# Expert weight blocks of 64 KB in place of 96 KB

## The edit

The weight block of an expert was 128 partitions of 64 + 128 numbers: the first weights, and beside them the second weights written twice, once for each half of the partitions. It now has 64 + 64: beside the first weights, partitions 0 to 63 hold the first 64 output columns of the second weights, partitions 64 to 127 the other 64. Each page's gated product, 64 partitions of 128, is therefore needed on both halves. The results of up now all lie on partitions 0 to 63, 512 columns; tanh runs on 64 x 512 in place of 128 x 256, and the gate is two operations, one for each half of e_h. Down makes two products of 64 columns for each page in place of one of 128, and the copy out of PSUM is rearranged to match.

```diff
--- before.py
+++ after.py
@@ -257,10 +257,10 @@
             c_bc = [sb(f"c_bc{i}", [P, SEQ]) for i in range(C_RING)]
             stack.pop()
         xs = [sb(f"xs{i}", [P, QUAD, DM]) for i in range(X_RING)]
-        ws = [sb(f"ws{i}", [P, QUAD, INTER + DM]) for i in range(W_RING)]
+        ws = [sb(f"ws{i}", [P, QUAD, P]) for i in range(W_RING)]
         xs_cm = [sb(f"xs_cm{i}", [P, QUAD * P]) for i in range(2)]
-        e_th = [sb(f"e_th{i}", [P, QUAD // 2 * P]) for i in range(2)]
-        e_h = [sb(f"e_h{i}", [P, QUAD // 2 * P]) for i in range(2)]
+        e_th = [sb(f"e_th{i}", [INTER, QUAD * P]) for i in range(2)]
+        e_h = [sb(f"e_h{i}", [P, QUAD * P]) for i in range(2)]
         e_out = [sb(f"e_out{i}", [P, QUAD, DM]) for i in range(R_RING)]
         got = [sb(f"got{i}", [P, TOPK, DM]) for i in range(G_RING)]
         o_tm = [sb(f"o_tm{i}", [P, TILES, DM]) for i in range(2)]
@@ -323,8 +323,9 @@
         counted, map_done, map_mm, map_out = sig("counted"), sig("map_done"), sig("map_mm"), sig("map_out")
         xs_in = [sig(f"xs_in{k}", 16) for k in range(X_RING)]
         ws_in = [sig(f"ws_in{k}", 16 * QUAD) for k in range(W_RING)]
-        xT_mm, xT_done, up_mm, eth_done, eh_done, down_e, eo_done = (
-            sig(n) for n in ("xT_mm", "xT_done", "up_mm", "eth_done", "eh_done", "down_e", "eo_done"))
+        xT_mm, xT_done, up_mm, eth_done, down_e, eo_done = (
+            sig(n) for n in ("xT_mm", "xT_done", "up_mm", "eth_done", "down_e", "eo_done"))
+        eh_done = sig("eh_done", 2)
         eo_out = [sig(f"eo_out{k}", 16) for k in range(R_RING)]
         got_in = [sig(f"got_in{k}", 16 * TOPK) for k in range(G_RING)]
         taken = sig("taken", TOPK)
@@ -771,21 +772,21 @@
                 pe.wait_ge(xT_done.sem, q + 1)
                 pe.wait_ge(ws_in[q % W_RING].sem, ws_in[q % W_RING].by(q // W_RING))
                 if q >= 2:
-                    pe.wait_ge(eh_done.sem, q - 1)
+                    pe.wait_ge(eh_done.sem, eh_done.by(q - 2))
                 for i in range(QUAD):
-                    half, at = i % 2 * INTER, i // 2 * P
-                    done = nc.tensor.matmul(u_bank[q % 2][half:half + INTER, at:at + P], ws[q % W_RING][:, i, 0:INTER],
+                    done = nc.tensor.matmul(u_bank[q % 2][0:INTER, i * P:(i + 1) * P], ws[q % W_RING][:, i, 0:INTER],
                                             xs_cm[q % 2][:, i * P:(i + 1) * P], start=True, stop=True)
                 done.then_inc(up_mm.sem, 1)
 
             def down(q):
-                pe.wait_ge(eh_done.sem, q + 1)
                 if q >= 2:
                     pe.wait_ge(eo_done.sem, q - 1)
-                for i in range(QUAD):
-                    half, at, to = i % 2 * INTER, i // 2 * P, i % 2 * 512 + i // 2 * P
-                    done = nc.tensor.matmul(r_bank[q % 2][:, to:to + P], e_h[q % 2][half:half + INTER, at:at + P],
-                                            ws[q % W_RING][half:half + INTER, i, INTER:], start=True, stop=True)
+                for k in range(2):
+                    pe.wait_ge(eh_done.sem, eh_done.by(q, k + 1))
+                    for i in range(QUAD):
+                        half, to = k * INTER, k * 512 + i * INTER
+                        done = nc.tensor.matmul(r_bank[q % 2][:, to:to + INTER], e_h[q % 2][half:half + INTER, i * P:(i + 1) * P],
+                                                ws[q % W_RING][half:half + INTER, i, INTER:], start=True, stop=True)
                 done.then_inc(down_e.sem, 1)
 
             pe.wait_ge(map_out.sem, 1)
@@ -938,9 +939,9 @@
                 act.wait_ge(down_e.sem, q + 1)
                 if q >= R_RING:
                     act.wait_ge(eo_out[q % R_RING].sem, eo_out[q % R_RING].by(q // R_RING - 1))
-                nc.scalar.activation(e_out[q % R_RING][:, :, :].rearrange("p (i k) d -> p k i d", k=2),
-                                     r_bank[q % 2][:, :].rearrange("p (k s) -> p k s", k=2)[:, :, 0:2 * P]
-                                     .rearrange("p k (i d) -> p k i d", i=2), ACT.Copy).then_inc(eo_done.sem, 1)
+                nc.scalar.activation(e_out[q % R_RING][:, :, :].rearrange("p i (k d) -> p k i d", k=2),
+                                     r_bank[q % 2][:, :].rearrange("p (k s) -> p k s", k=2)[:, :, 0:QUAD * INTER]
+                                     .rearrange("p k (i d) -> p k i d", i=QUAD), ACT.Copy).then_inc(eo_done.sem, 1)
                 act.wait_ge(eo_done.sem, q + 1)
                 act.dma_start(quad_of(ys_dram, q), e_out[q % R_RING][:, :, :]).then_inc(eo_out[q % R_RING].sem, 16)
 
@@ -968,8 +969,8 @@
                     take_x(q + 1)
                 act.wait_ge(up_mm.sem, q + 1)
                 if q >= 2:
-                    act.wait_ge(eh_done.sem, q - 1)
-                nc.scalar.activation(e_th[q % 2][:, :], u_bank[q % 2][:, 0:2 * P], ACT.Tanh, scale=0.5).then_inc(eth_done.sem, 1)
+                    act.wait_ge(eh_done.sem, eh_done.by(q - 2))
+                nc.scalar.activation(e_th[q % 2][:, :], u_bank[q % 2][0:INTER, :], ACT.Tanh, scale=0.5).then_inc(eth_done.sem, 1)
                 if q:
                     store_quad(q - 1)
                 for r in range(rows):
@@ -1307,7 +1308,9 @@
                 dve.wait_ge(eth_done.sem, q + 1)
                 if q >= 2:
                     dve.wait_ge(down_e.sem, q - 1)
-                gated_by(e_th[q % 2][:, :], u_bank[q % 2][:, 0:2 * P], e_h[q % 2][:, :]).then_inc(eh_done.sem, 1)
+                for k in range(2):
+                    gated_by(e_th[q % 2][:, :], u_bank[q % 2][0:INTER, :], e_h[q % 2][k * INTER:(k + 1) * INTER, :])\
+                        .then_inc(eh_done.sem, 1)
                 for i in range(rows * TILES):
                     if q < quads - 1 and SUM_AT[i] == q:
                         sum_tile(i)
@@ -1330,7 +1333,8 @@
 
 
     down = i["ffn_w_down"].transpose(0, 2, 1)
-    expert_w = np.concatenate([i["ffn_w_gate"].transpose(0, 2, 1), np.concatenate([down, down], 1)], 2)
+    expert_w = np.concatenate([i["ffn_w_gate"].transpose(0, 2, 1),
+                               np.concatenate([down[:, :, :DM // 2], down[:, :, DM // 2:]], 1)], 2)
 
     cols = np.zeros((P, 9), np.float32)
     for at, name in ((0, "attn_conv_b"), (2, "attn_dt_proj_b"), (4, "attn_D_skip"), (6, "attn_input_ln_w"),
```

## The computation

```python
top_w, top_idx = jax.lax.top_k(probs, TOP_K)        # TOP_K 8 of NUM_EXPERTS 160
...
h1 = jax.nn.silu(jnp.einsum('th,eih->eti', x, w_gate))   # w_gate [160, 64, 128]
h1w = h1 * combine.T[:, :, None]
routed = jnp.einsum('eti,ehi->th', h1w, w_down)          # w_down [160, 128, 64]
```

## Baseline

| | |
|---|---|
| time, median of 3 runs | 1636.64 us (1632.15 to 1640.22) |
| the profiled execution | 1633.29 us, span 1631.5 us |
| busy: TensorE, VectorE, GpSimd, ScalarE | 60%, 59%, 55%, 30% of the span |
| first load of tokens on the chain of waits to last down | about 1113 to 1441 us |
| gates in 1140 to 1260 us, in 1260 to 1440 us | 41, 55 |
| gathers issued before 1440 us, of 256 | 117 |
| granted clock by stretches of 20 us in the loop | 0.69 to 1.00 |
| issue of a store, of a load on ScalarE's queue | 0.37, 0.52 us |

### One profiled run, no edit

One profiled execution on the slowest core, in us unless ns is written; L12 is line 12 of the kernel. 1 busy time (PEld: TensorE's weight loads), 2 busy tenths in 40 slices (PEclk: granted clock), 3 DMA queues, 4 the chain that ended last, 5 costly groups with the idle time before them and its releaser, 6 DMA issues.

```text
span 1631.5 us, 14821 instructions
## 1 busy us (share of the span) xinstructions
PE 978.1 (60%) x4133; PEld 499.3 (31%) x4133; DVE 958.9 (59%) x1587; ACT 489.4 (30%) x963; POOL 892.7 (55%) x803
## 2 busy tenths in 40 slices
PE   3386976785885785785786874614766766620000
PEld 1132442342341342342342432303544544410000
DVE  2379689688788788788788885340111233342333
ACT  1334323323332332433423420102445444410000
POOL 1146342674675675675675866452000766677775
PEclk9588877887777887887887877656999878965555
DMA  2489611112112112111111211036999999952221
GB/s 80 136 246 294 186 49 39 52 58 64 57 51 66 60 52 65 60 54 64 58 57 55 84 50 34 33 92 174 311 308 339 338 328 325 335 146 64 64 64 49
DMA packets 277795, 205.60 MB, mean 126 GB/s; under 512 B 23369, under 2 KB 250698, under 8 KB 277714
## 3 DMA queue, kind: packets, MB, share of 16 engines
q1 hardware_dynamic: 141602, 109.04, 22.6%
q10 hardware_dynamic: 118832, 59.42, 12.4%
q0 software_dynamic: 17280, 36.21, 7.1%
HBM read 128.80 MB, written 75.78 MB: 125 GB/s over the span
## 4 chain that ended last, share of the span: by engine, by line
DVE 28%; PE 26%; DMA 14%; POOL 12%; issue 11%; ACT 8%; ACTq 1%; POOLq 0%; DVEq 0%
DMA xs<-slot_in 13%; POOL got L587 8%; DVE state L1029 7%; DVE dbx L1020 4%; PE y L622 4%; POOL slot_in L507 3%; DVE h_tm L1002 2%; PE t L712 2%; PE t L722 2%; PE t L723 2%; PE t L702 2%; PE t L690 2%; ACT da L823 1%; PE f_bank L596 1%; PE t L777 1%
## 5 line engine op out<-in xcount | busy, mean ns | idle before, releaser
L491 POOL TENSOR_TENSOR rd<-state,c_bc 128x1024 f32<-128x1024 f32 x128 | 301.8, 2359 | 191.3 <-issue 92.1
L587 POOL DMA_INDIRECT got<-slot_out,idx x256 | 246.5, 963 | 253.4 <-DMA slot_out<-e_out 153.1
L622 PE MATMUL y<-rd,ident 128*128 128x512 f32 x512 | 308.8, 735 | 3.9 <-POOL rd L491 3.9
L1029 DVE TENSOR_TENSOR_SCAN state<-da,dbx 128x1024 f32<-128x1024 f32 x128 | 291.9, 2281 | 16.3 <-ACT da L823 13.8
L507 POOL DMA_INDIRECT slot_in<-h_tm,idx x256 | 256.4, 1002 | 82.2 <-issue 63.2
L823 ACT ACTIVATE da<-dt,a_neg 128x511 f32<-128x511 f32 x256 | 175.9, 712 | 181.2 <-DVE state L1029 97.5
L986 DVE SCALAR_TENSOR_TENSOR e_h<-e_th,t 128x256 f32<-128x256 f32 x104 | 43.8, 421 | 275.5 <-ACT e_th L972 260.2
L1020 DVE TENSOR_TENSOR dbx<-dtx,b_bank 128x1024 f32<-128x1024 f32 x128 | 156.7, 1225 | 76.2 <-PE b_bank L604 72.5
L622 PEld LDWEIGHTS y<-rd,ident 128*128 128x128 f32 x512 | 104.9, 223 | 131.7 <-issue 120.6
L604 PE MATMUL b_bank<-b_cm,pick 48*128 48x512 bf16 x128 | 58.2, 455 | 101.1 <-DVE dbx L1020 92.0
L596 PE MATMUL b_bank<-ident,xs 128*128 128x128 f32 x208 | 38.2, 312 | 85.0 <-DMA xs<-slot_in 85.0
(11 more groups left out here) (222 smaller groups left out, 1603.1 us busy)
## 6 DMA issues: line engine op xcount, KB each, us to landing
ws<-in_expert_w SPq DMA_DIRECT2D x416, 96.0 KB
c_bc<-c_rows SPq DMA_DIRECT2D x128, 256.0 KB, 3.2
slot_in<-zero SPq DMA_DIRECT2D x52, 512.0 KB, 5.9
xs<-slot_in ACTq DMA_DIRECT2D x104, 256.0 KB, 5.6
slot_out<-e_out ACTq DMA_DIRECT2D x104, 256.0 KB, 4.4
slot_in<-h_tm,idx POOLq DMA_INDIRECT x256, 2.3
got<-slot_out,idx POOLq DMA_INDIRECT x256
x_tm<-in_x SPq DMA_DIRECT2D x8, 256.0 KB, 4.9
```

Source lines behind the costliest of these rows:

```text
L491: nc.gpsimd.tensor_tensor(rd[g % RD_RING][:, :, :], state[g % STATE_RING][:, :, :], c_bc[g % C_RING][:, :].rearrange("p (o s) -> p o s", o ...
L587: nc.gpsimd.indirect_dma_start(out=got[i % G_RING][:, j, :], out_offset=None, in_=ys_dram[0:quads_before(r) * QUAD * P, :], in_offset=bass ...
L622: done = nc.tensor.matmul(y_v[:, h, :], ident[:, :], rd[g % RD_RING][:, h, :], start=False, stop=g % NS == NS - 1)
L1029: nc.vector.tensor_tensor_scan(state[g % STATE_RING][:, :, :].rearrange("p h s -> p (h s)"), da[g % DA_RING][:, :, :].rearrange("p h s -> ...
```

## On the chip

The kernel now needs 2.0% more time.

The changed kernel takes 1665.91 us (median of 4 runs, 1662.78 to 1678.20), the kernel before 1634.74 us in the same comparison: ratio 1.020, 95% interval 1.014 to 1.026. It is slower, by 1.4 to 2.6%.

The account below looks back on a forecast made before the run. The prediction took the DMA engines to bound the expert stage: 43 us saved if DMA stayed the bound, shrunk by a 2.7 us quad floor and about 3.1 us where sums run to 19 us, giving 1618 us, range 1596 to 1643.

Parts of the forecast that it names:

- A packet's cost goes by bytes, up to 43 us if DMA stays the bound: Weights' DMA queue in the expert stage: 512 smaller packets save 0.42 us a quad, 43 us over 104 quads.
- the 19 us that the prediction kept for the whole change: Expert loop: gain left after the added work, 0.2 x 50 + 0.17 x 54 = 19 us.
- Down's weight loads take 1.04 us at full clock, and the quad's floor is near 2.7 us, set by ScalarE: Expert quad: sixteen loads take 1.04 against 0.52 us; ScalarE's 1.8 us activations and 0.9 us issues set the floor.
- TensorE was busy for under four fifths of every 20 us: Expert stage before the change: TensorE, ScalarE, VectorE and GpSimd each under four fifths busy, so DMA engines bind.
- The longer gates make VectorE late once in four quads, by some 1.5 us: Quads where sums run: 8 x 0.353 us of sums plus 1.36 us of gates leave about 3.1 us a quad.
- All of it reaches the end, since about 140 gathers stay behind the loop: After the expert loop: about 140 of 256 gathers remain whatever its speed, so the whole 19 us gain counts.
- Slower if, at the lower granted clock, TensorE exceeds 4 us a quad: 1655 us: TensorE in the expert loop: a third of the quads lose 1 us, giving 1655 us; slower had chance 0.16.
- ScalarE's floor near 2.7 us: ScalarE in each expert quad: 1.8 us of activations and 0.9 us of issues put the floor near 2.7 us.

## Review

### Why the prediction was wrong

**The main cause.** The change makes TensorE the bound of the expert loop. At full clock its transposes, up and down take 0.58 + 1.02 + 1.53 = 3.13 us a quad with no gap, where they took 0.58 + 0.59 + 0.71 = 1.88 us and DMA set 2.93 us; TensorE is busy for 119.78 of 120 us ahead of the gathers, 82.40 before. Of the 1.25 us, about 0.9 are overlap lost between two halves of TensorE's array (0.43 in up, 0.49 in down), and the rest is that down has sixteen loads and products in place of eight. Before, products for the two halves began two within 60 ns. In the changed kernel all of up lies on one half and its products begin one at a time; down has eight loads and products of one half ahead of the other's eight, and by the starts of its products the other half joins 0.50 us late. With only down's order changed so that the halves alternate, down fell to 1.04 us and the kernel from 1665.9 to 1645.5 us. With up's pages put back on alternate halves, the same eight instructions of up took 0.66 us in the trace instead of 1.09 us. In up each half writes its own partitions of PSUM, in down its own 512 columns of PSUM; whether the halves of the array or these places count was not separated.

That two halves can work side by side is what the Trainium skill states in "TensorEngine Tiling (Array Packing)", section Key Properties: "Different tiles can execute LdWeights and Matmul in parallel". This trace agrees, with two starts in 60 ns against one.

**Where the time was lost.** Ahead of the gathers a quad took 3.16 us in place of 2.93, three quads fewer in 120 us: some 9 us. Beside the gathers it took 3.60 us in place of 3.27, five quads fewer in 180 us: some 18 us. There 3.13 us at full clock would have been below the 3.27 us of before. With the mean granted clock of 0.91 it is an estimated 3.13/0.91 = 3.44 us, and the 8.9 of 180 us in which TensorE idled about make up the rest. The kernel before had a lower mean clock there, 0.86, and TensorE time to spare.

**A packet's cost goes by bytes, up to 43 us if DMA stays the bound.** The mechanism held, the size was too large. With blocks of 64 KB alone, the instructions of before and the second product left out in its right form, a packet on the weights' queue averaged 28.5% of 16 x 300 us over 53,104 packets, 25.8 ns for 456 bytes, against 35.5 ns for 683 bytes before: 0.057 against 0.052 ns a byte. At 9.7 ns for 227 bytes, 512 packets of 256 bytes less save an estimated 0.35 us a quad, where the prediction had 0.42 us. The quad fell by 0.26 us, and the kernel took 1612.7 us, 1.2% or some 19 us under the one before. That this is the 19 us that the prediction kept for the whole change is chance: the prediction had come to its 19 us by taking the added work off a larger saving. The DMA engines still showed a share of 1.04 at 296 GB/s, where it had been 1.07 at 319; why the smaller blocks did not keep the rate was not settled.

**Down's weight loads take 1.04 us at full clock, and the quad's floor is near 2.7 us, set by ScalarE.** This is the step that failed. The 1.04 us came from doubling the 0.52 us of eight loads, as if sixteen in the new order would run at the old pace. That pace was a pace of two halves side by side: in the new order the loads alone take 1.47 us and down 1.53. With the order alternating, down does take 1.04 us. And the sum had no term for up at all, whose eight instructions keep their shape and grew by 0.43 us because their results now share one half. TensorE's floor is 3.13 us, above the DMA's 2.93 us, so the gain turned into a loss. The reading that TensorE was busy for under four fifths of every 20 us was also slightly off: in 1120 to 1140 us it was 16.78 of 20 us, at a clock of 0.77.

**The longer gates make VectorE late once in four quads, by some 1.5 us.** The size of one such wait held, their number and so the cost did not: in the whole loop of the changed kernel TensorE waited for gates three times, 4.4 us together. Where TensorE had less to do the gates counted for more: with only down's order changed, TensorE waited 11.8 us for gates in 1260 to 1440 us. On the smaller blocks alone, a gate of three operations in place of one, 1.08 us together, took the kernel from 1612.7 to 1617.1 us, and the intervals overlap. The change's two gates take 1.39 us.

**All of it reaches the end, since about 140 gathers stay behind the loop.** This held. 117 gathers had been issued before 1440 us in the kernel before, 118 before 1470 us in the changed one. TensorE's last products ended between 1441 and 1442 us of 1631.5 in the kernel before and between 1470 and 1472 us of 1661.0 in the changed one: some 190 us of gathers and sums follow in both. So every microsecond of the loop is one of the kernel, in this direction too.

**Slower if, at the lower granted clock, TensorE exceeds 4 us a quad: 1655 us.** The engine was right, the condition held in part. The quads ahead of the gathers were slow at a granted clock of 1.00, where this case expected them to be fast. Beside the gathers the loss did come with the lower clock: quads over 4 us came in its short falls (down started at 1411.23 and 1416.99 us, 5.76 us apart), and at full clock a quad would have been under that of before. The prediction gave a slower kernel a chance of 0.16 and named only this path for it.

**What stays open.** The 53 us between blocks of 64 KB alone and the whole change do not add up from its parts: on the smaller blocks, up alone cost 8 us and a longer gate alone 4 us, with overlapping intervals, and in the whole change down's order cost 20 us. A sum on TensorE that is free until it passes 2.67 us a quad, what the loop reached on the smaller blocks, fits the runs on the smaller blocks and the changed kernel. It does not fit the kernel with only down's order changed: its sum is 2.64 us and its quad 2.93 us ahead of the gathers, with TensorE busy for 109.88 of 120 us and DMA at a share of 0.95. What held that kernel 33 us above the one with smaller blocks alone was not found, and ScalarE's floor near 2.7 us was not tested.

### What to carry to other kernels

A small product's time on TensorE belongs to its place on the array as much as to its shape: here an edit that put results on one half of the partitions, and let a run of eight products on one half go ahead of the other's, cost more than the bytes it saved. When a bound is relieved, add up the next engine's work in its new order, from the start of one instruction to the start of the next, before pricing the gain. And try the saving alone and the order alone: here the saving alone, in a kernel that leaves out the second product in its right form, made it 1.2% faster, and a better order alone brought the changed kernel from 2.0% over the one before to 0.6%.

### What was not expected of the hardware

With the pages of the kernel before listed two of one half and then two of the other (four loads and products each), products still began in pairs: up and down kept 0.66 and 0.72 us. With four pages of one half ahead of the other's four (eight loads and products each), the first four products began alone, one every 0.11 to 0.16 us, and the first pair came at 0.50 us, in all 38 quads of 1140 to 1260 us; down took 1.60 us in place of 1.11. A wait between the groups made no difference. These products have 64 columns, the former 128, and no run with a number between four and eight was made.

In the two kernels with up alternating and sixteen products in down, the granted clock fell to 0.50 (1.2 GHz) inside the first 100 us of the loop and stayed there to its end, while TensorE showed 40.00 of 40 us busy. Ahead of the fall it had been busy for 18.93 of 20 us in one of them and for 15.25 of 20 us in the other, and its last wait ended 1 to 2 us ahead of it: 0.91 us for tokens in the one, 1.87 us in the other. In the changed kernel, as busy, the clock stayed at 1.00 for the whole first stretch; it fell three times beside the gathers, each time about 1 us after a wait of 0.75 to 1.56 us, and came back each time. What keeps it low was not found; it cost far more than the overlap gave, 1782 and 1706 us against 1666.
